# A graph layer's scatter stage: group 0 of the edges worked on beside the last node batch, and the flag read ahead of the last landing

## The diff under test

Group 0's transposes, matmuls, targets and message are put between the instructions of batches 47 and 48. The casts, statistics and chain steps that they need go to VectorE's batches 43 to 46. Group 0 is scattered when all batches but 48 are stored; its edges with a target in batch 48 are flagged by seven small operations, and they join the list. Group 1 waits for the stores of batch 48. At the end GpSimd loads the flag before it waits for the last scatters, and waits for the last landing behind the branch.

```diff
@@ -384,12 +387,14 @@
 
 
             for s in range(XSLOTS):
-                pool.wait_ge(out_stored[s], STORES[s])
+                pool.wait_ge(out_stored[s], STORES[s] - (16 * QUADS if s == LAST % XSLOTS else 0))
             pool.wait_ge(dump_stored, 16)
 
             def scatter(g, k):
 
                 t = g * QUAD + k
+                if t == QUAD:
+                    pool.wait_ge(out_stored[LAST % XSLOTS], STORES[LAST % XSLOTS])
                 if k == 0:
                     pool.wait_ge(y_ready, g + 1)
                     pool.wait_ge(sidx_ready, g + 1)
@@ -416,24 +421,29 @@
                     fetch_list()
                 for k in range(QUAD):
                     scatter(g, k)
+            pool.reg_mov(round_no, 1)
+            pool.wait_ge(slow_ready, 1)
+            slow = pool.value_load(slow_i[0:1, 0:1], min_val=0, max_val=1)
+            pool.wait_ge(dump_stored, 16)
+            pool.wait_ge(r_ready, 1)
             for k in range(QUAD):
                 pool.wait_ge(scattered[k], 16 * NG)
 
-            def add_sums(n):
-                pool.reg_add(round_no, round_no, 1)
-                pool.wait_ge(dump_stored, 16)
-                pool.wait_ge(r_ready, round_no)
+            def scatter_sums():
                 nc.gpsimd.indirect_dma_start(
                     out, bass.IndirectOffsetOnAxis(ap=ridx[:, :], axis=0),
                     rsum[:, :], None, compute_op=ALU.add).then_inc(r_scattered, 16)
-                pool.wait_ge(r_scattered, 16 * (n + 1))
-
-            pool.reg_mov(round_no, 0)
-            add_sums(0)
-            slow = pool.value_load(slow_i[0:1, 0:1], min_val=0, max_val=1)
+
+            scatter_sums()
             with pool.If(slow == 1):
+                pool.wait_ge(r_scattered, 16)
                 with pool.Fori(0, ET) as t:
-                    add_sums(t + 1)
+                    pool.reg_add(round_no, round_no, 1)
+                    pool.wait_ge(dump_stored, 16)
+                    pool.wait_ge(r_ready, round_no)
+                    scatter_sums()
+                    pool.wait_ge(r_scattered, 16 * (t + 2))
+            pool.wait_ge(r_scattered, 16)
 
 
         @block.tensor
@@ -472,22 +482,19 @@
                 pe.wait_ge(attr_loaded[gm], 16 * (g // RING + 1) if isinstance(g, int) else 4 * (g - gm) + 16)
                 if not isinstance(g, int) or g:
                     pe.wait_ge(z_relu, g)
-                nc.tensor.matmul(ps[:, 0, :], w1_sb[:, :], attr[:, gm, :], start=True, stop=True).then_inc(z_done, 1)
-
-            def node_step(b, more):
+                if isinstance(g, int) and g == 1:
+                    pe.wait_ge(clash_ready, 1)
+                nc.tensor.matmul(ps[:, 3 if isinstance(g, int) and g == 0 else 0, :], w1_sb[:, :], attr[:, gm, :], start=True, stop=True).then_inc(z_done, 1)
+
+            def node_step(b):
 
                 turn(b, 2)
                 lin(b, 0)
                 turn(b, 3)
                 lin(b, 1)
-                if more:
-                    turn(b + 1, 0)
-                else:
-                    pe.wait_ge(e_loaded, E_PREP)
-                    z(0, 0)
+                turn(b + 1, 0)
                 lin(b, 2)
-                if more:
-                    turn(b + 1, 1)
+                turn(b + 1, 1)
                 lin(b, 3)
 
             turn(0, 0)
@@ -504,9 +511,9 @@
             lin(0, 3)
             with pe.Fori(0, ROUNDS) as i:
                 for b in range(1, XSLOTS + 1):
-                    node_step(i * XSLOTS + b, True)
-            for b in range(ROUNDS * XSLOTS + 1, NB):
-                node_step(b, b < LAST)
+                    node_step(i * XSLOTS + b)
+            for b in range(ROUNDS * XSLOTS + 1, LAST):
+                node_step(b)
 
 
             def rows(g, gm):
@@ -524,7 +531,8 @@
                 if not isinstance(g, int) or g:
                     pe.wait_ge(y_ready, g)
                 for k in range(QUAD):
-                    last = nc.tensor.matmul(ps[:, 3, k * P:(k + 1) * P], msg[:, gm % 2, k * P:(k + 1) * P], lw_sb[:, :],
+                    bank = 2 if isinstance(g, int) and g == 0 else 3
+                    last = nc.tensor.matmul(ps[:, bank, k * P:(k + 1) * P], msg[:, gm % 2, k * P:(k + 1) * P], lw_sb[:, :],
                                             start=True, stop=True, skip_group_check=True)
                 last.then_inc(y_done, 1)
@@ -551,20 +559,39 @@
                 if more:
                     rows(g + 1, (gm + 1) % RING)
 
-            pe.wait_ge(added[0], NB)
-            pe.wait_ge(added[1], NB)
-            rows(0, 0)
-
+
+            pe.wait_ge(e_loaded, E_PREP)
+            pe.wait_ge(relu_done[2], LAST)
             turn_edges(0, 0)
+            pe.wait_ge(relu_done[3], LAST)
+            z(0, 0)
+            pe.wait_ge(e_hT, 1)
+            turn(LAST, 2)
+            lin(LAST, 0)
+            pe.wait_ge(srcg_ready, 1)
+            for k in range(QUAD):
+                last = nc.tensor.transpose(ps[:, 0, k * P:(k + 1) * P], srcg[:, 0, WINDOW + k:WINDOW + k + 1].to_broadcast([P, P]),
+                                           ident[:, :])
+            last.then_inc(rows_ready, 1)
+            pe.wait_ge(z_relu, 1)
+            turn(LAST, 3)
+            lin(LAST, 1)
             w(0, 0)
+            lin(LAST, 2)
+            pe.wait_ge(relu_done[2], NB)
+            e_lin(0, 0)
+            lin(LAST, 3)
+
             z(1, 1)
-            e_lin(0, 0)
             pe.wait_ge(added[2], NB)
             pe.wait_ge(added[3], NB)
             rows(1, 1)
+            pe.wait_ge(y_ready, 1)
             turn_edges(1, 1)
+            w(1, 1)
             z(2, 2)
-            w(1, 1)
+            pe.wait_ge(added[0], NB)
+            pe.wait_ge(added[1], NB)
             rows(2, 2)
             with pe.Fori(0, (NG - 5) // RING) as i:
                 for g in range(2, RING + 2):
@@ -649,26 +676,24 @@
             norm(1, 1, 1)
             relu_quad(0, 3)
 
-            def node_step(i, s, last):
+            def node_step(i, s, beside=lambda: None):
                 b = i * XSLOTS + s
                 s1 = (s + 1) % XSLOTS
-                norm(b, s, 2, lambda: e_root(0, 0, 2 * QUAD) if last else root(b + 1, s1))
+                norm(b, s, 2, lambda: root(b + 1, s1))
                 relu_quad(b, 0)
                 norm(b, s, 3)
                 relu_quad(b, 1)
-                if last:
-                    relu_quad(b, 2)
-                    relu_quad(b, 3)
-                    return
                 norm(b + 1, s1, 0)
                 relu_quad(b, 2)
                 norm(b + 1, s1, 1)
+                beside()
                 relu_quad(b, 3)
 
 
             def relu_z(g, s):
                 act.wait_ge(z_done, g + 1)
-                nc.scalar.activation(z_sb[:, s, :], ps[:, 0, :], ACT.Relu, bias=b1_sb[:, 0:1]).then_inc(z_relu, 1)
+                bank = 3 if isinstance(g, int) and g == 0 else 0
+                nc.scalar.activation(z_sb[:, s, :], ps[:, bank, :], ACT.Relu, bias=b1_sb[:, 0:1]).then_inc(z_relu, 1)
 
             def e_root(pair, h, n):
                 act.wait_ge(e_var, pair + 1)
@@ -687,34 +712,39 @@
 
             with act.Fori(0, ROUNDS) as i:
                 for b in range(1, XSLOTS + 1):
-                    node_step(i + b // XSLOTS, b % XSLOTS, False)
-            for b in range(ROUNDS * XSLOTS + 1, NB):
-                node_step(b // XSLOTS, b % XSLOTS, b == LAST)
-
-
+                    node_step(i + b // XSLOTS, b % XSLOTS)
+            for b in range(ROUNDS * XSLOTS + 1, LAST - 1):
+                node_step(b // XSLOTS, b % XSLOTS, lambda: e_root(0, 0, 2 * QUAD) if b == LAST - 2 else None)
+            node_step((LAST - 1) // XSLOTS, (LAST - 1) % XSLOTS, lambda: e_norm(0, 0))
             act.wait_ge(e_loaded, E_PREP)
             act.wait_ge(out_stored[2], STORES[2])
-            e_norm(0, 0)
+
+            def relu_edges(g, s):
+                act.wait_ge(e_turned, g + 1)
+                nc.scalar.activation(hTe[:, s, :], ps[:, 2, :], ACT.Relu).then_inc(e_hT, 1)
+
+            norm(LAST, LAST % XSLOTS, 2)
+            relu_edges(0, 0)
+            relu_quad(LAST, 0)
             relu_z(0, 0)
+            norm(LAST, LAST % XSLOTS, 3)
+            for q in range(1, QUADS):
+                relu_quad(LAST, q)
 
             def y_rows(g):
 
                 act.wait_ge(y_done, g + 1)
-                nc.scalar.activation(xdst[:, bass.ts(g, QUAD), :].rearrange("p t f -> p (t f)"), ps[:, 3, :],
+                bank = 2 if isinstance(g, int) and g == 0 else 3
+                nc.scalar.activation(xdst[:, bass.ts(g, QUAD), :].rearrange("p t f -> p (t f)"), ps[:, bank, :],
                                      ACT.Copy).then_inc(y_ready, 1)
 
             def edge_step(g, gm, pair, more, root_n):
 
-                act.wait_ge(e_turned, g + 1)
-                nc.scalar.activation(hTe[:, gm % 2, :], ps[:, 2, :], ACT.Relu).then_inc(e_hT, 1)
+                relu_edges(g, gm % 2)
                 if more:
```

(179 more changed lines are left out.)

## The program it belongs to

```python
h = jnp.maximum(_layernorm(x, axis=-1), 0.0)          # x: (100000, 128) f32
W = jax.nn.relu(edge_attr @ mlp_w1 + mlp_b1) @ mlp_w2 + mlp_b2   # 25000 edges x 50
messages = W * h[dst]
agg = jax.ops.segment_sum(messages, src, num_segments=h.shape[0])
x = x + (h + agg) @ lin_w + lin_b
```

## Baseline

| | |
|---|---|
| median of 3 runs | 745.98 us |
| profiled execution, its own time | 746.06 us |
| its span | 744.3 us |
| busy PE / DVE / ACT / POOL | 75 / 76 / 65 / 82% |
| 196 scatters (L398, POOL) | 304.7 us busy, 1555 ns each |
| idle before them | 70.1 us, of it 54.9 us issue |
| 196 gathers (L363, POOL) | 192.0 us busy, 979 ns each |
| chain that ended last | PE 47%, DVE 19%, POOL 18%, issue 10% |

### Profiler output for the unedited kernel

The page is one execution under the profiler, slowest core; times in us unless marked ns, Lnnn a source line. Parts: engine busy times, 40 slices in busy tenths (PEclk is TensorE's granted clock), DMA queues, the critical chain, the costliest instruction groups (busy, mean ns, idle before and its releaser), DMA issues.

```text
span 744.3 us, 14420 instructions
## 1 busy us (share of the span) xinstructions
PE 555.5 (75%) x3649; PEld 414.2 (56%) x3649; DVE 565.7 (76%) x2576; ACT 481.2 (65%) x1155; POOL 612.5 (82%) x651
## 2 busy tenths in 40 slices
PE   3999999999999999999999999999998200000000
PEld 2778887887888888888555565555566200000000
DVE  8999999999999999999899999999999200000000
ACT  5898899999999999998677777777776000000000
POOL 4888888888888888888388888888888888888883
PEclk9999999999999999999999999999999555555555
DMA  8799998999999998995466766666676444444432
GB/s 316 258 331 332 343 341 330 350 332 344 338 333 335 346 336 334 349 336 202 130 115 117 127 118 114 114 114 117 116 127 111 51 35 36 35 35 35 35 35 18
DMA packets 79306, 147.39 MB, mean 198 GB/s; under 512 B 9623, under 2 KB 60492, under 8 KB 66990
## 3 DMA queue, kind: packets, MB, share of 16 engines
q1 hardware_dynamic: 44574, 121.26, 46.3%
q0 software_dynamic: 34704, 25.85, 24.9%
HBM read 69.67 MB, written 77.40 MB: 198 GB/s over the span
## 4 chain that ended last, share of the span: by engine, by line
PE 47%; DVE 19%; POOL 18%; issue 10%; DMA 2%; ACT 1%; DVEq 1%; SPq 0%; POOLq 0%
PE ps L462 22%; POOL out_dram L398 18%; PE ps L447 14%; DVE eqs L941 8%; PE ps L453 7%; DVE stat L924 3%; PE ps L543 1%; DVE stat L835 1%; DVE xs L967 1%; PE ps L475 1%; PE ps L527 1%; DMA xs<-x_dram 1%; DMA out_dram<-xdst,sidx 1%; ACT hne L682 1%; DVE chain L798 1%
## 5 line engine op out<-in xcount | busy, mean ns | idle before, releaser
L398 POOL DMA_INDIRECT out_dram<-xdst,sidx x196 | 304.7, 1555 | 70.1 <-issue 54.9
L625 ACT ACTIVATE hn<-xs,chain 128x128 f32<-128x128 f32 x539 | 232.1, 487 | 2.3 <-DVE chain L822 2.3
L363 POOL DMA_INDIRECT xdst<-x_dram,dst_i x196 | 192.0, 979 | 33.1 <-issue 33.1
L462 PE MATMUL ps<-lw_sb,hT 128*128 128x128 f32 x1568 | 212.4, 279 | 0.0
L462 PEld LDWEIGHTS ps<-lw_sb,hT 128*128 128x128 f32 x1568 | 191.1, 192 | 4.2 <-issue 1.2
L835 DVE BATCH_NORM_STATS2 stat<-xs 128x6 f32<-128x128 f32 x776 | 176.9, 274 | 0.0
L830 DVE TENSOR_TENSOR xs<-ps,xs 128x512 f32<-128x512 f32 x196 | 134.1, 684 | 7.5 <-PE ps L453 2.1
L447 PE MATMUL ps<-ident,hn 128*128 128x128 f32 x784 | 126.7, 285 | 12.9 <-ACT hn L625 12.4
L357 POOL TENSOR_SCALAR hn<-xs,chain 128x128 f32<-128x128 f32 x245 | 110.4, 454 | 16.5 <-DVE chain L822 9.0
L447 PEld LDWEIGHTS ps<-ident,hn 128*128 128x128 f32 x784 | 85.3, 142 | 62.9 <-issue 51.8
L941 DVE SCALAR_TENSOR_TENSOR eqs<-ps,srcg,before 128x384 bf16<-128x384 f32 x196 | 117.0, 608 | 0.2 <-issue 0.2
(11 more groups left out here) (106 smaller groups left out, 514.9 us busy)
## 6 DMA issues: line engine op xcount, KB each, us to landing
xs<-x_dram SPq DMA_DIRECT2D x48, 1024.0 KB, 7.3
out_dram<-xs SPq DMA_DIRECT2D x48, 1024.0 KB, 5.2
y_dram<-xdst SPq DMA_DIRECT2D x49, 256.0 KB, 2.6
xs<-attr_t_dram SPq DMA_DIRECT2D x49, 100.0 KB
xdst<-x_dram,dst_i POOLq DMA_INDIRECT x196
out_dram<-xdst,sidx POOLq DMA_INDIRECT x196, 3.3
xs<-x_dram SPq DMA_DIRECT2D x2, 512.0 KB, 4.3
out_dram<-xs SPq DMA_DIRECT2D x4, 256.0 KB
```

The lines of the kernel that those rows point to most:

```text
L363: nc.gpsimd.indirect_dma_start(xdst[:, t, :], None, x, bass.IndirectOffsetOnAxis(ap=dst_i[:, t:t + 1], axis=0)).then_inc(gathered_early if ...
L398: nc.gpsimd.indirect_dma_start(out, bass.IndirectOffsetOnAxis(ap=sidx[:, t:t + 1], axis=0), xdst[:, t, :], None, compute_op=ALU.add).then_ ...
L462: last = nc.tensor.matmul(ps[:, QUADS + q, k * P:(k + 1) * P], hT[:, q, k * P:(k + 1) * P], lw_sb[:, :], start=(q % 2 == 0 and k == 0), st ...
L625: last = nc.scalar.activation(hn[:, q, k, :], xs[:, s, t, :], ACT.Identity, bias=chain[:, s, 7, t:t + 1], scale=chain[:, s, 6, t:t + 1])
```

## Measured

New time over old: 1.0151, so slower.

The changed kernel takes 757.78 us (754.95 to 759.1, 6 runs) against 745.99 us before: 1.0151 times, 95% interval 1.013 to 1.0172. It is 11.8 us slower. The profiled execution took 758.65 us (span 756.9 us, 12.6 us longer than before).

The account below looks back on a forecast made before the run. TensorE and nearly full VectorE were taken to bound the node batches, GpSimd's unbroken scatters the stretch from 365.5 us. Sum: 746.0 + 6.6 (later scatters) - 2.2 (end) = 750.4 us, range 746.2 to 753.5 us.

Parts of the forecast that it names:

- group 1's start: ScalarE's normalization of group 2 ends about 1.6 us later; with the batches' 5 us, group 1 starts near 379.5 us.
- The batches: Node batches 43 to 46: about 6.2 us of added VectorE work, little to spare, so they end some 5 us later.
- The first scatter: GpSimd's first scatter of group 0 starts near 368 us, 2.4 us later than before.
- The end: After the list's scatter: flag and branch, now beside a landing, give back an estimated 2.2 us.
- The rival: Play between engines absorbs VectorE's extra work, scatters start 2.7 us earlier, 741 us; faster by over 0.3%: chance 0.12.

## Review

### Why the prediction was wrong

It forecast slower, by 4.4 us, with a range that ended at 753.5 us. The direction was right; the size was not: the kernel is 11.8 us slower, at 757.78 us.

**The main cause.** The largest part of the loss is the order in which the work of groups 0 and 1 was woven into batch 48. VectorE takes the reciprocal for the second pair of groups (2 and 3) ahead of group 0's targets and of the last two additions of batch 48, but ScalarE takes the square root for it only behind group 0's rows. VectorE stops 3.96 us, TensorE waits 3.23 us for the additions and then runs in part at 1.2 GHz. With the square root taken ahead of group 0's rows the kernel took 752.85 us, 4.9 us less. With the third `z` (group 2's product of its edge attributes) also put back ahead of group 1's second matmul it took 748.91 us, 8.9 us less in all. The second cause is the VectorE work that was put into four full batches: alone, on the kernel before, it cost 6.0 us (751.69 us). Both together are 14.9 us, more than the 11.8 measured. Of the 3.1 us between them the trace with both orders mended shows 2.2 us as what the change does gain, 1.2 us up to group 1's start and about 1.0 us at the end; the other 0.9 us are not traced, and the runs of one kernel spread over more than that.

**Where it failed: group 1's start.** The prediction had ScalarE's normalization of group 2, which stands ahead of group 1's rows, end 1.6 us later for the new order of TensorE, and group 1 start that much later besides the delay of the batches. This term measured 7.6 us: the stretch from the step of batch 47 to group 1's first scatter grew from 29.7 to 37.3 us. The normalization ended 4.6 us later within it, and from there to the scatter 2.9 us more passed, with matmuls of 2.07 us in place of 1.12. The order of TensorE was seen, and it is the small part: with the square root already moved, putting the third `z` back made that normalization end 0.9 us earlier and the stretch 2.3 us shorter. The wait of VectorE on ScalarE was not seen, and it is the large part: moving the square root alone made the stretch 6.5 us shorter. TensorE's and ScalarE's orders had been worked through, but VectorE's extra work was only added up. Two engines that each keep their own order can hold each other up without either being full. "DVE: scalar operands, raw-bit mode, write accounting and state across instructions" of the Trainium skill (section Flops that outlive an instruction) calls VectorE's queue "one in-order queue"; the trace agrees: targets whose input was ready at 364.56 us came at 368.64.

**The clock was not in the sum.** With TensorE's wait of 3.23 us left in place but filled with matmuls, the kernel took 755.82 us and the same stretch was 3.2 us shorter (34.1 us). The sum had taken every matmul at the durations of a trace in which TensorE had no such gaps.

**The batches: mechanism right, size within what executions vary.** The prediction put about 6.2 us of work into batches that had 0.15 us each to spare and let them end some 5 us later (the parts that it names add up to 6.1 us, and its 379.5 us for group 1 lies 6.5 us behind 372.96, not 6.6; both are small beside the miss). In the changed kernel's trace four batches took 4.8 us more. In the four other traces with the same early work they took 4.6, 5.5, 6.7 and 6.7 us more, the longest where the clock fell to 0.64 and 0.51 behind gaps of TensorE. That a forecast without the clock comes within 0.2 us of the changed kernel's trace is in part luck of that execution.

**The first scatter.** Forecast near 368 us, measured at 369.61: its rows were there at 366.36, its targets at 368.64. It is off the path, because group 1 starts 16.8 us after it, and a group's four scatters take 7.5 us.

**The end.** The gain from taking the flag and the branch beside a landing was estimated at 2.2 us; the trace shows 1.0 us (after the list's scatter 8.5 us in place of 9.4, ahead of it 4.1 in place of 4.2).

**The other side.** The rival, that VectorE's extra work is absorbed and the time falls to 741 us, is refuted by the run with that work alone, 6.0 us slower.

### What to carry to other kernels

When work is woven into another stage, walk through every engine's order, also the one that does not bound the stage: an instruction that waits for another engine's late answer blocks all that stand behind it. Here moving one square root ahead of two instructions gave 4.9 us. Swapping two matmuls gave another 3.9 us by the medians, 2.3 us of it in the stretch that the swap changed. Work moved ahead of a deadline costs its full length if it lands where its engine is already full (6.8 of 7 us); the place to try for it, not run here, is where that engine waits: VectorE did so for 4.4 us between 345 and 373 us in the kernel before.

### What the runs showed of the hardware

TensorE's clock fell after short gaps. A single wait of 1.59 us in the edge stage was followed by matmuls of 2.07 or 2.08 us (1.13 at the full clock) in three of the kernels. With the wait at 0.68 us the matmul took 1.13, and in the kernel before, behind a wait of 0.92 us, 1.12.

The same gaps do not always cost the same. In the batches TensorE was busy 5.0 of 7 us with gaps of up to 2.0 us. Behind them the clock stayed at 1.00 in the changed kernel's trace, and in two others it was 0.64 and 0.51. One of these two kernels has the same instructions up to that point as the changed kernel, and its batch took 9.7 us in place of 7.9. This may be why the changed kernel's six runs spread over 4.2 us where 13 runs of the kernel before spread over 2.7; the ten runs with both orders mended fall into two clusters, 747.5 to 749.0 us at a mean granted clock of 0.889 or 0.890 and 749.8 to 751.3 us at 0.885. No run tested what decides between them.
